# A macaron layer with relative attention: the dense part as one unrolled stream of 16 groups

## The edit

The dense part becomes straight code of 21 steps over 16 groups, one group to a step and stage. In step g the first norm works on group g+4, the turning of its rows on g+3, FFN, tanh, residual and second norm on g+2, the turning of those rows on g+1, q and k products on g, and v and the copies out of PSUM on g-1. x has five buffers and is loaded ahead. PSUM is split into two tensors of two banks and one of four (q and k). The values are kept in two buffers of one batch each and stored per batch. VectorE adds bo; GpSimd keeps the inverse roots.

```diff
@@ -34,6 +34,7 @@
 GROUP = 4
 ROWS = GROUP * P
 GROUPS = B * S // ROWS
+X_RING = 5
 def at_once(eng, sem, value):
@@ -62,6 +63,28 @@
 def broadcast_groups(row, n=GROUP):
     return row.unsqueeze(1).to_broadcast([P, n, D])
+def row_stats(eng, src, stats):
+    for t in range(GROUP):
+        ins = eng.bn_stats(stats[:, t, :], src[:, t, :])
+    return ins
+def row_moments(eng, stats, moments):
+    for t in range(GROUP):
+        ins = eng.bn_aggr(moments[:, t, :], stats[:, t, :])
+    return ins
+def normal_rows(eng, src, moments, scale, out):
+    for t in range(GROUP):
+        ins = eng.tensor_scalar(out[:, t, :], src[:, t, :], moments[:, t, 0:1], scale[:, t:t + 1],
+                                ALU.subtract, ALU.mult)
+    return ins
 def layer_norm(eng, src, stats, moments, variance, scale, sems, at, out, twice):
@@ -252,193 +275,251 @@
 def dense_phase(nc, keep, a):
     with ExitStack() as ctx:
...
+        def ring(n, name, shape, dt=F32):
+            return [ctx.enter_context(nc.sbuf_tensor(f"de_{name}{k}", shape, dt)) for k in range(n)]
...
+        def sems(n, name):
+            return [sem(f"{name}{k}") for k in range(n)]
+        x = ring(X_RING, "x", [P, GROUP, D])
+        x1, x1_bo, z1, z2, act_in = (ring(2, n, [P, GROUP, D]) for n in ("x1", "x1_bo", "z1", "z2", "act_in"))
+        z1T, z2T = ring(2, "z1T", [P, C, ROWS]), ring(2, "z2T", [P, C, ROWS])
         (stats1, moments1, variance1, scale1), (stats2, moments2, variance2, scale2) = (
...
+            (ring(2, f"stats{n}_", [P, GROUP, 6]), ring(2, f"moments{n}_", [P, GROUP, 2]),
+             ring(2, f"variance{n}_", [P, GROUP]), ring(2, f"scale{n}_", [P, GROUP])) for n in (1, 2))
+        qk = ring(2, "qk", [P, 3, C, ROWS])
+        values = ring(2, "values", [P, H * P])
+        ps_a, ps_b = (ctx.enter_context(nc.psum_tensor(f"de_ps_{n}", [P, 2, 512], F32)) for n in ("a", "b"))
+        ps_qk = ctx.enter_context(nc.psum_tensor("de_ps_qk", [P, 4, 512], F32))
...
+        value_rows = a["values"].rearrange("(h b) p n -> b p h n", b=B)
         block = ctx.enter_context(nc.Block())
+        def real(g):
+            return 0 <= g < GROUPS
+        steps = range(-4, GROUPS + 1)
         @block.sync
         def _(sp):
...
+            def load(g):
+                sp.dma_start(x[g % X_RING][:, :, :], rows[:, g, :, :]).then_inc(x_in[g % X_RING], 16)
+            for g in range(X_RING):
+                load(g)
+            for g in steps:
+                if real(g - 1) and g % 2 == 0:
+                    b = (g - 1) // 2
+                    sp.wait_ge(v_copied, g)
+                    sp.dma_start(value_rows[b], values[b % 2][:, :].rearrange("p (h n) -> p h n", n=P))\
+                        .then_inc(v_out[b % 2], 16)
+                if real(g - 1):
+                    b, k = (g - 1) // 2, (g - 1) % 2
+                    for o, copied in ((2, k_copied), (0, q_copied), (1, q_copied)):
+                        sp.wait_ge(copied, g)
+                        dst = a["qk_rows"][o, b, :, k * ROWS:(k + 1) * ROWS]
+                        sp.dma_start(dst.rearrange("(c p) s -> p c s", p=P), qk[k][:, o, :, :])\
+                            .then_inc(qk_out[k], 16)
+                if real(g + 2):
+                    sp.wait_ge(x1_bo_ready, g + 3)
+                    sp.dma_start(x1_rows[:, g + 2, :, :], x1_bo[g % 2][:, :, :]).then_inc(x1_out[g % 2], 16)
+                    if real(g + 2 + X_RING):
+                        sp.wait_ge(x1_ready, g + 3)
+                        load(g + 2 + X_RING)
             for k in range(2):
...
+                sp.wait_ge(x1_out[k], 16 * GROUPS // 2)
+                sp.wait_ge(qk_out[k], 16 * 3 * GROUPS // 2)
+                sp.wait_ge(v_out[k], 16 * B // 2)
         @block.tensor
         def _(pe):
...
+            for g in steps:
+                if real(g + 3):
+                    pe.wait_ge(z1_ready, g + 4)
+                    if real(g - 2):
+                        pe.wait_ge(v_copied, g - 1)
+                    elif real(g + 2):
+                        pe.wait_ge(zT1, g + 3)
+                    turn_rows(pe, ps_a, lambda t, f: z1[(g + 3) % 2][:, t, f * P:(f + 1) * P], keep["ident"])\
+                        .then_inc(turned1, 1)
+                if real(g + 2):
+                    pe.wait_ge(zT1, g + 3)
+                    if real(g):
+                        pe.wait_ge(zT2, g + 1)
+                    elif real(g + 1):
+                        pe.wait_ge(biased, g + 2)
+                    rows_times(pe, ps_b, z1T[g % 2], keep["w3"]).then_inc(ffn, 1)
+                if real(g - 1):
+                    if real(g + 3):
+                        pe.wait_ge(zT1, g + 4)
+                    elif real(g - 2):
+                        pe.wait_ge(v_copied, g - 1)
+                    rows_times(pe, ps_a, z2T[(g - 1) % 2], keep["wv"]).then_inc(v_mm, 1)
+                if real(g + 1):
+                    pe.wait_ge(z2_ready, g + 2)
+                    if real(g + 2):
+                        pe.wait_ge(biased, g + 3)
+                    else:
+                        pe.wait_ge(zT2, g + 1)
+                    turn_rows(pe, ps_b, lambda t, f: z2[(g + 1) % 2][:, t, f * P:(f + 1) * P], keep["ident"])\
+                        .then_inc(turned2, 1)
+                if real(g):
+                    pe.wait_ge(zT2, g + 1)
+                    if real(g - 1):
+                        pe.wait_ge(q_copied, g)
+                        pe.wait_ge(k_copied, g)
+                    for i, w in enumerate(("wq", "wk")):
+                        for f in range(C):
+                            for kk in range(C):
+                                ins = pe.matmul(ps_qk[:, 2 * i + f, :], keep[w][:, kk, f * P:(f + 1) * P],
+                                                z2T[g % 2][:, kk, :], start=(kk == 0), stop=(kk == C - 1))
+                    ins.then_inc(qk_mm, 1)
         @block.scalar
         def _(act):
...
+            for g in steps:
+                if real(g + 3):
+                    act.wait_ge(turned1, g + 4)
+                    if real(g + 1):
+                        act.wait_ge(ffn, g + 2)
+                    act.activation(z1T[(g + 3) % 2][:, :, :], ps_a[:, :, :], ACT.Copy).then_inc(zT1, 1)
+                if real(g - 1):
+                    k = (g - 1) % 2
+                    act.wait_ge(qk_mm, g)
+                    if g > 2:
+                        act.wait_ge(qk_out[k], 16 * 3 * ((g - 1) // 2))
+                    for o in range(2):
+                        for f in range(C):
+                            ins = act.activation(
+                                qk[k][:, o, f, :].rearrange("p (t u g) -> p t g u", u=P // GAPS, g=GAPS),
+                                ps_qk[:, f, :].rearrange("p (t g u) -> p t g u", u=P // GAPS, g=GAPS),
+                                ACT.Identity, bias=keep["b_qk"][:, o, f:f + 1])
+                    ins.then_inc(q_copied, 1)
+                if real(g + 2):
+                    act.wait_ge(biased, g + 3)
+                    act.activation(act_in[g % 2][:, :, :], act_in[g % 2][:, :, :], ACT.Tanh).then_inc(tanhed, 1)
+                if real(g + 1):
+                    act.wait_ge(turned2, g + 2)
+                    if real(g - 1):
+                        act.wait_ge(v_mm, g)
+                    act.activation(z2T[(g + 1) % 2][:, :, :], ps_b[:, :, :], ACT.Copy).then_inc(zT2, 1)
         @block.vector
         def _(dve):
...
+            def copy_keys(g):
+                k = g % 2
+                dve.wait_ge(qk_mm, g + 1)
+                if g > 1:
+                    dve.wait_ge(qk_out[k], 16 * 3 * (g // 2))
+                for f in range(C):
+                    ins = dve.tensor_scalar(qk[k][:, 2, f, :], ps_qk[:, 2 + f, :], keep["b_qk"][:, 2, f:f + 1], None,
+                                            ALU.add)
+                ins.then_inc(k_copied, 1)
+            def statistics1(g):
+                dve.wait_ge(x_in[g % X_RING], 16 * (g // X_RING + 1))
+                row_stats(dve, x[g % X_RING], stats1[g % 2]).then_inc(stats1_ready, 1)
+                at_once(dve, stats1_ready, g + 1)
+                row_moments(dve, stats1[g % 2], moments1[g % 2]).then_inc(moments1_ready, 1)
+                dve.wait_ge(moments1_ready, g + 1)
+                dve.tensor_scalar(variance1[g % 2][:, :], moments1[g % 2][:, :, 1], EPS, None, ALU.add)\
+                    .then_inc(variance1_ready, 1)
+            def normalise1(g):
+                dve.wait_ge(scale1_ready, g + 1)
+                if real(g - 2):
+                    dve.wait_ge(turned1, g - 1)
+                normal_rows(dve, x[g % X_RING], moments1[g % 2], scale1[g % 2], z1[g % 2]).then_inc(z1_ready, 1)
+            def add_bias(g):
+                dve.wait_ge(ffn, g + 1)
+                dve.tensor_tensor(act_in[g % 2][:, :, :], ps_b[:, :, :].rearrange("p a (t d) -> p (a t) d", d=D),
+                                  broadcast_groups(keep["b_ffn"][:, :]), ALU.add).then_inc(biased, 1)
```

(144 more changed lines are left out.)

## The program it belongs to

```python
x = x + 0.5 * ffn(layernorm(x))            # x: 8 x 1024 x 256, f32
x = x + attention(layernorm(x))            # 16 heads of 16, relative position scores
x = x + 0.5 * ffn(layernorm(x))

def ffn(x):                                # three 256 x 256 products in a row
    return tanh(x @ weight @ aux_weight1 @ aux_weight2 + bias)

def attention(x):                          # inner layernorm with ln_g, ln_b
    q, k, v = xn @ Wq + bq, xn @ Wk + bk, xn @ Wv + bv
    scores = (q + u_bias) @ k.T + relative_shift((q + v_bias) @ (pe @ Wp).T)
    return softmax(scores * 16 ** -0.5) @ v @ Wo + bo
```

## Where the time went without the edit

| | |
|---|---|
| time, median of 3 runs | 3821.3 us (3819.82 to 3822.86) |
| profiled execution, time / span | 3820.24 / 3818.5 us |
| PE / DVE / ACT / POOL busy over the span | 89% / 48% / 61% / 33% |
| first norm of the dense part begins / attention's first instruction | 42.2 / 484.0 us |
| mean granted TensorE clock over the span | 0.961 |
| in the stretch from 60 to 420 us: PE / DVE / ACT / POOL busy | 243.5 / 196.7 / 98.7 / 66.9 us |
| granted TensorE clock in the six 60 us windows of that stretch | 0.74, 0.86, 0.81, 0.79, 0.86, 0.89 |
| DMA share in the same windows | 0.14, 0.40, 0.34, 0.26, 0.25, 0.26 |
| one copy of 512 columns with q's bias (ACT), x64 | 1172 ns |
| last store of the dense part: the values, 8192 KB | 30.3 us from issue to landing |

### Its profile

How to read it: one execution, slowest core, us unless ns; L and a number is a source line. 1 busy time by engine, 2 the same in 40 slices (tenths; PEclk the granted TensorE clock), 3 DMA queues, 4 the chain that set the end, 5 groups by cost and what they waited for, 6 DMA issues and landing times. The chain is left out here.

```text
span 3818.5 us, 86185 instructions
## 1 busy us (share of the span) xinstructions
PE 3384.0 (89%) x24380; PEld 1856.3 (49%) x24380; DVE 1830.7 (48%) x3584; ACT 2312.8 (61%) x3252; POOL 1265.6 (33%) x1228
## 2 busy tenths in 40 slices
PE   3677579999999999999999999999999999999776
PEld 2445334444444444444444444444444444444565
DVE  3555324444444444444444444444444444444444
ACT  1222247666777666667677677666776667776322
POOL 1111023333333333333333333333333333333100
PEclk7888879999999999999999999999999999999888
DMA  2332489999999999999999999999999999999543
GB/s 82 110 110 96 161 283 376 374 374 373 375 375 371 375 372 370 372 373 375 372 376 374 373 373 373 376 374 374 374 374 371 375 374 374 374 375 376 163 115 88
DMA packets 467980, 1221.60 MB, mean 320 GB/s; under 512 B 92144, under 2 KB 176624, under 8 KB 467952
## 3 DMA queue, kind: packets, MB, share of 16 engines
q1 hardware_dynamic: 467952, 1221.25, 88.5%
HBM read 624.38 MB, written 596.65 MB: 320 GB/s over the span
## 5 line engine op out<-in xcount | busy, mean ns | idle before, releaser
L724 DVE CUSTOM_DVE_ANT_0 at_pos_in<-at_ps_con,at_pos_in 128x1024 f32<-128x1024 f32 x1024 | 1254.0, 1225 | 1606.4 <-PE at_ps_con L612 1425.8
L761 POOL TENSOR_SCALAR at_pos_in<-at_pos_in,at_neg_max 128x1024 f32<-128x1024 f32 x1024 | 1146.3, 1119 | 1908.1 <-DVE at_neg_max L724 1908.1
L692 ACT ACTIVATE at_pos_out<-at_ps_pos 128x1024 f32<-128x1024 f32 x1024 | 1049.4, 1025 | 629.8 <-PE at_ps_pos L612 629.8
L701 ACT ACTIVATE at_prob<-at_ps_turn 128x512 f32<-128x512 f32 x2048 | 1110.6, 595 | 362.2 <-PE at_ps_turn L635 362.2
L612 PE MATMUL at_ps_con<-at_right,at_left 32*128 32x512 f32 x4096 | 1156.2, 640 | 153.3 <-DVE at_neg_max L724 151.8
L612 PE MATMUL at_ps_pos<-at_right,at_left 32*128 32x512 f32 x4096 | 1163.8, 644 | 46.9 <-DMA at_right<-scratch_pos_rows 39.0
L635 PEld LDWEIGHTS at_ps_turn<-keep_ident,at_pos_in 128*128 128x128 f32 x8192 | 898.7, 143 | 627.0 <-issue 428.7
L635 PE MATMUL at_ps_turn<-keep_ident,at_pos_in 128*128 128x128 f32 x8192 | 1113.7, 279 | 1.4 <-POOL at_pos_in L761 0.2
L647 PE MATMUL at_ps_pv<-at_prob,at_v_aug 128*32 128x512 f32 x4096 | 545.3, 605 | 0.8 <-issue 0.8
L612 PEld LDWEIGHTS at_ps_con<-at_right,at_left 32*128 32x128 f32 x4096 | 308.2, 183 | 344.9 <-ACT at_pos_out L692 198.8
L658 PEld LDWEIGHTS at_ps_head<-keep_fold,at_head_T 128*128 128x128 f32 x2048 | 247.8, 191 | 195.7 <-DVE at_head_T L732 148.6
(11 more groups left out here) (82 smaller groups left out, 1357.6 us busy)
## 6 DMA issues: line engine op xcount, KB each, us to landing
scratch_scores<-at_pos_out SPq DMA_DIRECT2D x1024, 512.0 KB, 7.5
at_pos_in<-scratch_scores SPq DMA_DIRECT2D x1024, 512.0 KB, 7.7
at_left<-scratch_qk_rows SPq DMA_DIRECT2D x512, 64.0 KB, 5.2
scratch_qk_rows<-de_qk SPq DMA_DIRECT2D x48, 512.0 KB, 5.0
de_x<-in_L_attn_x_dram SPq DMA_DIRECT2D x16, 512.0 KB, 6.4
scratch_x<-de_x_bo SPq DMA_DIRECT2D x16, 512.0 KB, 3.0
scratch_values<-de_values SPq DMA_DIRECT2D x1, 8192.0 KB, 30.3
at_right<-scratch_pos_rows SPq DMA_DIRECT2D x256, 32.0 KB, 5.7
```

What stands on the lines that cost most here:

```text
L692: act.activation(pos_out[:, t.slot, :], ps_pos[:, :, :].rearrange("p a m -> p (a m)"), ACT.Copy)\
L701: act.activation(prob[t.t // QUAD % 2][:, 4 * n:4 * n + 4, k * P:(k + 1) * P], ps_turn[:, n, :].rearrange("p (j i) -> p j i", i=P), ACT.Exp)\
L724: dve.tensor_tensor_reduce(pos_in[:, t.slot, :], ps_con[:, :, :].rearrange("p a m -> p (a m)"), pos_in[:, t.slot, :], -SCALE, 3.0e38, ALU. ...
L761: pool.tensor_scalar(pos_in[:, t.slot, :], pos_in[:, t.slot, :], -1.0, neg_max[:, t.slot:t.slot + 1], ALU.mult, ALU.add).then_inc(shifted, 1)
```

## Measured

Change in run time: -4.1%.

| | before | after |
|---|---|---|
| time, median | 3822.1 us (4 runs, 3819.8 to 3827.4) | 3666.4 us (4 runs, 3663.4 to 3673.1) |
| profiled execution's own time / span | 3820.24 / 3818.5 us | 3663.37 / 3661.5 us |
| PE / DVE / ACT / POOL busy | 89% / 48% / 61% / 33% | 92% / 50% / 63% / 34% |
| dense part, from its first norm to attention's first instruction | 441.8 us | 330.83 - 42.31 = 288.5 us |

The ratio is 0.9593, with a 95% interval from 0.9576 to 0.961: 155.7 us less, of which the dense part shows 153.3 us.

A forecast was written before the change was run, and what follows sets the result against it. TensorE was to bound the dense part: 40 us to the first q product, 199 for full steps, 45 for the last four, 13 for the end, 297 in place of 441.8 us; 3821 - 145 = 3676 us, range 3655 to 3712.

The forecast's parts named there:

- the main mechanism: Dense part: with each product turned or copied a stage ahead, TensorE becomes the bound and is close to always busy.
- the full step: Dense part: 16.6 us a group, from 16.0 us of TensorE work; 12 full steps with their q product take 199 us.
- GpSimd's addition: Dense part before: GpSimd adding bo was one of three things TensorE's waiting was put to; it also slowed VectorE's norm.
- the norms: Dense part before: one of three things TensorE's waiting was put to, within 24.6 us a group.
- From the first norm to the first q product: Start of the dense part: about 40 us, at a lower clock.
- The last four steps: Near the end of the dense part: the four steps that lack stages take 45 us.
- That copy and the stores: End of the dense part: copying the last values and storing 2.5 MB takes 13 us.
- The store of the values: End of the dense part: 8 MB took 30.3 us; values now leave per batch, with 2.5 MB in the last term.
- a late load: Dense part before: a load issued late was one of three things TensorE's waiting was put to.
- VectorE: Dense part: busy 13.4 us a group before, about 14.5 us now with bo, so below the 16.6 us step.
- the rival way, a clock at half: Dense part: groups take 31 us instead of 16, sixteen cost 240 us more, kernel 3916 us; chance of slower 0.03.

## Afterwards

### Why the prediction was right

The forecast was 3676 us, 3655 to 3712, and the kernel took 3666.4 us against 3822.1 us before. The direction, the main mechanism and the size held. One term of the sum, the full step, was sized too large, and one of the three things that the waiting was put to, GpSimd's addition, was no cause that could be measured.

**The main cause.** Before, TensorE stood idle while the norms were made and x was on its way: from 120 to 420 us its turns waited 78.4 us for the norms, it was busy 208.4 of 300 us, and its granted clock was 0.79 to 0.89 in the five windows. Two groups took 49.1 us, 24.6 us each. Now a group takes 15.52 us, and in the windows from 120 to 240 us TensorE is busy 60.00 of 60 us at a granted clock of 1.00. The dense part fell from 441.8 to 288.5 us. By far the most of it is idle time and not clock, by an estimate from these rows: 208.4 of 300 us are 34.1 us in 49.1, two groups at full clock are 2 x 15.52 = 31.0 us, so of the 18 us that two groups gained about 15 were idle time and 3 the lower clock. That TensorE is what bounds a step now is shown by a run with half of the v product left out: 1.72 us less TensorE work made a step 1.72 us shorter, and the dense part 24.2 us.

**A full step of 16.6 us.** This is the mis-sized term: measured 15.52 us. I had added up 16.0 us, q and k by the distance of starts but the rest by durations (1.94 us for sixteen turns, 3.6 us for an FFN or v product), and put 0.6 us on top for gaps. Starts give less: 0.87 us for eight turns, 3.45 us for each product, 6.87 us for q and k, and there are no gaps. The twelve full steps took 272.10 - 84.04 = 188.1 us and not 199; the first of them took 17.29 us, as its q product began at half clock, and the others 15.52.

**The rest of the sum.** From the first norm to the first q product 40 us were forecast; it was 84.04 - 42.31 = 41.7 us. The last four steps were forecast at 45 us and took 47.7, to the last copy of the values at 319.77 us. That copy and the stores were forecast at 13 us and took 11.1. The forecast dense part of 297 us came out 8.5 us too long: 11 us too much for the full steps and 2 for the end, and 4.4 too little for the other two terms. So the total came out nearer than its largest term, by errors that partly cancel.

**The store of the values.** The prediction let the values leave per batch and only the last 2.5 MB be waited for. With the values stored at the end again the dense part was 20.5 us longer: 23.3 us more behind the last copy of values, and 2.8 us less before it, where TensorE came to full clock earlier.

**What the waiting hung on.** The prediction put it to a late load, the norms, and GpSimd's addition of bo. The last one failed: put back on GpSimd in the new order it made 1.3 us (289.8 against 288.5 us), and moved to VectorE in the old order, with x loaded early, it gave 2.3 us. Both are within the 2.8 us by which the same code differed. The late load held: in the old order, with x loaded a round ahead and the rounds written out, the dense part took 386.4 us, 55.4 us less. (How much of that is the loop was not run alone.) There TensorE's turns still waited 33.8 us for the norms from 120 to 360 us, at a clock of 0.89 to 0.91. From the old order with x loaded early and bo on VectorE (384.1 us) to the kernel after (288.5 us) it is 95.6 us, the largest part of the gain. It holds the order in stages, the first norm split into two pieces, PSUM split into three tensors, and the store per batch. Without the 20.5 us of the store, about 75 us are left for the first three together. The split of PSUM was not run alone, so its share is open.

**Stages alone.** The prediction took for granted that with each product turned or copied a stage ahead TensorE would be the bound. The order alone does not give that. With three buffers of x, the first norm joined (its statistics and its scaling in one piece, with the wait for GpSimd's root between) and bo on GpSimd, the staged kernel had a dense part of 366.7 us, half of the gain lost. Alone, three buffers cost 28.1 us, the joined norm 7.4 and bo 1.3: 36.8 us, where the three together cost 78.2. In the kernel after, VectorE has 0.92 + 0.90 + 1.01 = 2.8 us idle in a step of 15.52, in three waits. bo on GpSimd fits into that, the joined norm nearly, and the late load does not. That the three together cost more than their sum because they draw on the same idle time is my reading, and not shown: with all three, VectorE waited 43.6 us for x, 24.8 for roots and 12.4 for the tanh between 120 and 360 us, at a granted clock of 0.86 to 0.92. Pairs of them were not tried.

**VectorE.** Forecast at 14.5 us a group with bo, it was busy 47.6 of 60 us, 12.3 us in a step. The forecast added bo and left the stretched norm in: beside GpSimd's additions the second norm had taken 5.4 us once in two groups, and it went back to 1.38. The clock rose as forecast, and the rival way, a clock at half, did not come. Its sum of 240 us, 16 groups of 15 us more, held nothing for the store at the end that it names.

**What is left.** The profiled spans differ by 157.0 us and the dense parts by 153.3. Attention and the closing part are the same code and took 3334.5 us before and 3330.7 after. Attention alone took 3101.3 us before and 3096.0 after, and between 3099.9 and 3125.7 us in the other eight profiled executions, with the same code. So 3.8 us lie within what chips and executions differ by, and they have no cause that I can show.

### What to carry to other kernels

When one engine is to be the bound, add up its work by the distance of starts at full clock, then look for the second engine's idle time in a step. Here it was 2.8 us in a step of 15.52: it paid for a wait of 1.1 us almost in full, and not for one of 7 us. A load can be late by the stores that are issued ahead of it from the same engine: with three buffers, x's buffer was free at 191.54 us and the load was issued at 198.95 us, behind five stores; five buffers instead of three were worth 28.1 us. And a last store that everybody waits for is cheap to split: 8192 KB at the end cost 20.5 us more than the same bytes per batch, 23.3 us behind the last copy.

### What the runs showed of the hardware

In two pairs of a GpSimd and a VectorE instruction, both working in SBUF, the one that came second stood until the first had ended, or nearly. With bo on GpSimd, the first of the four instructions of the norm took 2.43 us in place of 0.40, until GpSimd's 2.35 us addition had ended, and the other three their usual time. The timeline of that run has the two, and its list for the tile de_z the shortest, median and longest of the four in ns:

```profile
200.88 2.35 POOL L521 TENSOR_TENSOR de_x_bo<-de_x,keep_bo 128x1024 f32<-128x1024 f32 x1
200.95 3.40 DVE L85 TENSOR_SCALAR de_z<-de_x,de_moments,de_scale 128x256 f32<-128x256 f32 x4 [1.12 <-POOL de_scale L516]
...
L85 DVE TENSOR_SCALAR de_z<-de_x,de_moments,de_scale x4: 402/405/2430, 201.0 to 203.9; 128x256 f32<-128x256 f32 x4
```

The other way round, with bo on VectorE, GpSimd's root of 128 x 4 elements, issued behind VectorE's addition, took 1.91 us in place of 1.01:

```profile
197.04 1.22 DVE L485 TENSOR_TENSOR de_x_bo<-de_x,keep_bo 128x1024 f32<-128x1024 f32 x1
197.22 1.91 POOL L521 TENSOR_TENSOR de_scale<-de_variance,keep_minus_half 128x4 f32<-128x4 f32 x1 [6.70 <-DVE de_variance L479]
```

The Trainium skill, page "SBUF — State Buffer", section "Who interferes with whom", says that the two share a pair of ports as an exclusive lock. A VectorE instruction contends for it in a mode that uses two ports, or with two inputs in SBUF against a GpSimd instruction that reads SBUF, and the one that comes second blocks. VectorE's addition of bo has two inputs in SBUF; in which mode the norm's instruction ran, the traces do not show. The times of both traces agree with a second one that blocks: the stretched norm instruction ends at 200.95 + 2.43 = 203.38 us, 0.15 us after GpSimd's addition (200.88 + 2.35), and the root ends 0.87 us after VectorE's addition does at 198.26 us.
